# Gated attention written out sequence by sequence, pooled means on four column groups, new orders in the ternary and the low-rank section

## The diff under test

In the ternary section VectorE works on a fourth pair further ahead (`sweep_four`), the Newton steps of the second inverse square root go to GpSimd (`RsqrtPool`) and are needed only at the last scaling; the scale for rounding no longer contains the root. VectorE takes one of the four copies of the turned hidden rows from ScalarE, and TensorE turns the old pair before the next one. In the low-rank section the weights that the first products need are turned first, through four banks, with VectorE taking two of the copies; the other weights are turned inside the second step, and the first products of a pair are moved from the start of the following step to the end of its own. The gated attention is written out over 16 single sequences with up to three sequences of look-ahead; the sigmoid becomes a Tanh on ScalarE with the addition and the factor 0.5 folded into two VectorE operations, so that the addition on GpSimd and the reciprocal over 256 columns go away. The pooled means are made by 16 matmuls of 32 by 256 outputs on four column groups, one copy and two transposes.

```diff
+class RsqrtPool:
...
+        for k in (1, 5, 9):
+            link(k, pool.tensor_tensor(t, h, y, ALU.mult))
+            link(k + 1, pool.tensor_tensor(u, t, y, ALU.mult))
+            link(k + 2, pool.tensor_tensor(t, u, self.c[:, :], ALU.add))
+            link(k + 3, pool.tensor_tensor(y, t, y, ALU.mult))
+        return y
...
+def sweep_four(eng, step):
+
+
+    pairs = [Pair(NS * n, n + 1) for n in range(TURNS)] + [None] * 3
+    step(None, None, None, pairs[0])
+    step(None, None, pairs[0], pairs[1])
+    step(None, pairs[0], pairs[1], pairs[2])
+    with eng.Fori(1, TURNS - 2) as i:
+        step(*(Pair(NS * (i + n), eng.snap(i + n + 1) if n >= 0 else i) for n in (-1, 0, 1, 2)))
+    for n in range(TURNS - 2, TURNS + 1):
+        step(*pairs[n - 1:n + 3])
...
+                    r = rs1.pool(pool, q.v)
...
+                    pool.tensor_tensor(deq[:, 1, :], am_kept[:, :], r, ALU.mult).then_inc(s_dq, 1)
...
+                    if old:
+                        turn_back(old, 0, 0)
+                        turn_back(old, 0, 1).then_inc(s_qT[1][0], 1)
...
+                        turn_back(old, 1, 0).then_inc(s_qT[1][1], 1)
...
-                    if old:
-                        for s in range(NS):
-                            act.wait_ge(s_qT_ps[1][s], old.v)
-                            for m in range(2):
-                                cp = act.activation(hqT[s][:, 4 * m:4 * m + 4, :],
-                                                    T2[s][m][:, :].rearrange("p (c t) -> p c t", c=4),
-                                                    ACT.Identity, bias=g.nmagic[:, 0:1])
-                            cp.then_inc(s_qT[1][s], 1)
...
+                def factor(q, k):
                     t = tmp[:, k, :]
-                    dve.tensor_tensor(t, r, am[:, k, :], ALU.mult).then_inc(s_f1[k], 1)
-                    dve.wait_ge(s_f1[k], v)
-                    dve.tensor_scalar(t, t, 1e-5, 1.0 / QMAX, ALU.max, ALU.mult).then_inc(s_f2[k], 1)
-                    dve.wait_ge(s_f2[k], v)
-                    dve.tensor_scalar(deq[:, k, :], t, wmean[:, k:k + 1], None, ALU.mult).then_inc(s_deq[k], 1)
-                    dve.reciprocal(fac[:, k, :], t).then_inc(s_f3[k], 1)
-                    dve.wait_ge(s_f3[k], v)
-                    dve.tensor_tensor(fac[:, k, :], fac[:, k, :], r, ALU.mult).then_inc(s_fac[k], 1)
-                    dve.wait_ge(s_deq[k], v)
+                    dve.tensor_scalar(t, am[:, k, :], 1e-5 * 1e-5 ** 0.5, 1.0 / QMAX, ALU.max, ALU.mult
+                                      ).then_inc(s_f2[k], 1)
+                    dve.wait_ge(s_f2[k], q.v)
+                    dve.reciprocal(fac[:, k, :], t).then_inc(s_fac[k], 1)
+
+                def dequant(q):
+                    dve.scalar_tensor_tensor(out=deq[:, 0, :], in0=tmp[:, 0, :], scalar=wmean[:, 0:1],
+                                             in1=r0[:, q.pair], op0=ALU.mult, op1=ALU.mult).then_inc(s_deq, 1)
+                    dve.wait_ge(s_deq, q.v)
...
+                def step(old, cur, nxt, far):
                     if cur:
+                        if old:
+                            dve.wait_ge(s_kept, old.v)
                         for s in range(NS):
                             dve.wait_ge(s_gelu[s], cur.v)
                             dve.tensor_reduce(am[:, 1, s:s + 1], hh[s][:, :], AX.X, ALU.max,
                                               apply_absolute_value=True).then_inc(s_am[1][s], 1)
+                        for s in range(NS):
+                            dve.wait_ge(s_am[1][s], cur.v)
+                        if old:
+                            for s in range(NS):
+                                dve.wait_ge(s_scaled[1][s], old.v)
+                        factor(cur, 1)
                     if old:
-                        dve.tensor_copy(deq_old[:, :], deq[:, 1, :]).then_inc(s_dq, 1)
-                        dve.wait_ge(s_dq, old.v)
-                    if cur:
-                        for s in range(NS):
-                            dve.wait_ge(s_am[1][s], cur.v)
-                            dve.wait_ge(s_sq[s], cur.v)
-                        factors(1, rs1.vector(dve, ss[:, :], 1.0 / F, 1e-5, cur.v), cur.v)
+                        dve.wait_ge(s_qT_ps[1][1], old.v)
+                        dve.tensor_scalar(hqT[1][:, 4:8, :], T2[1][1][:, :].rearrange("p (c t) -> p c t", c=4),
+                                          MAGIC, None, ALU.subtract).then_inc(s_qT2, 1)
+                    if far:
+                        for s in range(NS):
+                            if nxt:
+                                dve.wait_ge(s_scaled[0][s], nxt.v)
+                            ln.vector_norm(dve, s, far.b(s))
+                        for s in range(NS):
+                            dve.wait_ge(ln.s_xn[s], far.v)
+                            dve.tensor_reduce(am[:, 0, s:s + 1], ln.xn[s][:, :], AX.X, ALU.max,
+                                              apply_absolute_value=True).then_inc(s_am[0][s], 1)
                     if nxt:
                         take_h(nxt, 0)
                         take_h(nxt, 1)
+                    if far:
+                        for s in range(NS):
+                            dve.wait_ge(s_am[0][s], far.v)
+                        if nxt:
+                            for s in range(NS):
+                                dve.wait_ge(s_h[s][1], nxt.v)
+                        factor(far, 0)
+                        dequant(far)
                     if old:
+                        dve.wait_ge(s_dq, old.v)
                         for s in range(NS):
                             b = old.b(s)
                             dve.wait_ge(s_y[s], old.v)
                             dve.wait_ge(s_bo[s], old.v)
                             dve.scalar_tensor_tensor(out=g.x[:, b, :], in0=T2[s][0][:, 0:D],
-                                                     scalar=deq_old[:, s:s + 1], in1=g.x[:, b, :], op0=ALU.mult,
+                                                     scalar=deq[:, 1, s:s + 1], in1=g.x[:, b, :], op0=ALU.mult,
                                                      op1=ALU.add).then_inc(s_x[s], 1)
                         for s in range(NS):
-                            dve.wait_ge(s_x[s], old.v)
+                            dve.wait_ge(s_x[s], old.v + 1)
                             apart(dve, g)
                             dve.bn_stats(g.stats[:, old.b(s), :], g.x[:, old.b(s), :])
-                sweep_pairs(dve, step)
+                    if cur:
+                        for s in range(NS):
+                            dve.wait_ge(s_sq[s], cur.v)
+                        rs1.vector(dve, ss[:, :], 1.0 / F, 1e-5, cur.v)
+                sweep_four(dve, step)
...
             @block.tensor
             def _(pe):
                 def step(old, cur, nxt):
+                    if old:
+                        for s in range(NS):
+                            pe.wait_ge(s_scaled[1][s], old.v)
+                            pe.wait_ge(s_x[s], old.v)
+                            for f in range(FC):
+                                mm = pe.transpose(T2[s][f // 4][:, f % 4 * P:f % 4 * P + P],
+                                                  hs[s][:, f * P:f * P + P], g.ident[:, :])
+                            mm.then_inc(s_qT_ps[1][s], 1)
...
+        lots += [([w["wi"][:, f + m, c * P:c * P + P] for m in range(4)],
                  wiT[:, c, f * P:(f + 4) * P].rearrange("p (m n) -> p m n", m=4)) for c in range(DC) for f in fours]
+        EARLY = len(lots)
...
+                for n in range(EARLY):
+                    turn_w(n)
+                w_taken(pe, EARLY - 1)
...
+                    if cur and not old:
+                        for n in range(EARLY, len(lots)):
+                            turn_w(n)
+                        w_taken(pe, len(lots) - 1)
+                        for s in range(NS):
+                            first(cur, s)
                     if old:
-                        for s in range(NS):
-                            first(old, s)
                         for s in range(NS):
                             expert(old, s, 0)
...
+                    if cur and old:
+                        for s in range(NS):
+                            first(cur, s)
...
+                def step(n, has):
+                    if has(0):
+                        logits(n)
+                    if has(-1):
+                        mix(n - 1)
+                    if has(2):
+                        turn(n + 2)
+                    if has(1):
+                        query(n + 1)
+                        gate(n + 1)
+                    if has(0):
+                        turn_probs(n)
+                each_step(2, step)
...
+                    if has(1):
+                        act.wait_ge(s_z, n + 2)
+                        act.activation(z[(n + 1) % 2][:, :], z[(n + 1) % 2][:, :], ACT.Tanh, scale=0.5
+                                       ).then_inc(s_tz, 1)
```

(170 more changed lines are left out.)

317 lines of the change are left out of this document (132 added, 185 removed).

## The program it belongs to

```python
x   = x + L1_xattn(layernorm(x), ctx)
x   = x + L1_ffn(layernorm(x));  x = x + L2_xattn(layernorm(x), ctx);  x = x + L2_ffn(layernorm(x))
x   = x + L3_xattn(layernorm(x), ctx);  x = x + L3_ffn(layernorm(x))

def L1_ffn(x):                       # ternary weights, both layers
    def bitlinear(x, w, b):
        xq = act_quant(rmsnorm(x))   # scale = 127 / max|row|, round, clip, divide by the scale
        wq = weight_quant(w)         # scale = 1 / mean|w|, round to -1, 0, 1, divide by the scale
        return xq @ wq.T + b
    return bitlinear(gelu(bitlinear(x, w1, b1)), w2, b2)        # 256 -> 1024 -> 256

def L2_ffn(x):                       # 8 low-rank experts, the two best by token
    scores = softmax(x @ gate_w.T + gate_b);  val_sum = sum of the two best scores
    for e in the two best: out += val_sum * (relu(x @ wi.T + bi + (x @ lora_A[e].T) @ lora_B[e].T) @ wo.T + bo)

def L3_xattn(x, memory):             # gated attention, one head of 256
    normed = rmsnorm(x) * norm_w;  v_pool = concat([normed, memory])      # 128 + 128 keys
    logits = (normed @ q_w.T) @ (v_pool @ k_w.T).T / 16, causal over the first 128 keys
    h_tilde = softmax(logits) @ v_pool
    alpha = sigmoid(x @ gate_w.T + gate_b)
    return (1 - alpha) * x + alpha * h_tilde

def L3_ffn(x):                       # attention whose projections are mixed of 4 experts
    pooled = x.mean(axis=1)          # over the 128 tokens of a sequence
    logits = relu(pooled @ Wg1 + bg1) @ Wg2 + bg2               # top two, softmax: mixing weights
    ...
```

## The kernel as it stood

| what | value |
|---|---|
| time, median of 3 runs | 1306.21 us (1304.42 to 1306.44) |
| profiled execution: its own time / its span | 1306.78 us / 1305.1 us |
| granted TensorE clock, mean | 0.893 of full speed |
| PE (TensorE matmul) busy | 1043.8 us, 80% |
| DVE (VectorE) busy | 944.5 us, 72% |
| ACT (ScalarE) busy | 759.8 us, 58% |
| POOL (GpSimd) busy | 224.5 us, 17% |

### One profiled run, no edit

One profiled execution on the slowest core, in us unless ns is written; L12 is line 12 of the kernel. 1 busy time (PEld: TensorE's weight loads), 2 busy tenths in 40 slices (PEclk: granted clock), 3 DMA queues, 4 the chain that ended last, 5 costly groups with the idle time before them and its releaser, 6 DMA issues. The chain is left out here.

```text
span 1305.1 us, 28371 instructions
## 1 busy us (share of the span) xinstructions
PE 1043.8 (80%) x9218; PEld 855.0 (66%) x9218; DVE 944.5 (72%) x2609; ACT 759.8 (58%) x2808; POOL 224.5 (17%) x326
## 2 busy tenths in 40 slices
PE   4999936579999624547999969999988776688885
PEld 3888723257888413436787858999977676466664
DVE  4888877767887667786777735666657884589994
ACT  2877766767888537776776751211213231488884
POOL 1233200012222000001222200000002210233331
PEclk8999989669999956777999979999998886699998
DMA  7131000000000000004321000000000000000001
GB/s 246 48 117 48 10 0 1 0 13 15 15 12 13 2 0 1 0 0 97 82 77 52 9 1 1 0 0 0 1 17 14 20 16 1 1 2 1 0 0 66
DMA packets 44422, 32.59 MB, mean 25 GB/s; under 512 B 16185, under 2 KB 43457, under 8 KB 44353
## 3 DMA queue, kind: packets, MB, share of 16 engines
q1 hardware_dynamic: 44352, 31.72, 8.1%
HBM read 23.32 MB, written 2.10 MB: 19 GB/s over the span
## 5 line engine op out<-in xcount | busy, mean ns | idle before, releaser
L734 ACT ACTIVATE L1a_pr<-L1a_scores,L1a_nm 128x128 f32<-128x128 f32 x256 | 92.8, 414 | 4.2 <-DVE L1a_nm L805 3.5
L734 ACT ACTIVATE L2a_pr<-L2a_scores,L2a_nm 128x128 f32<-128x128 f32 x256 | 90.6, 391 | 5.9 <-DVE L2a_nm L805 5.9
L734 ACT ACTIVATE L0a_pr<-L0a_scores,L0a_nm 128x128 f32<-128x128 f32 x256 | 90.6, 390 | 4.1 <-DVE L0a_nm L805 4.1
L734 ACT ACTIVATE L3f_pr<-L3f_scores,L3f_nm 128x128 f32<-128x128 f32 x256 | 90.2, 401 | 3.3 <-DVE L3f_nm L805 3.3
L734 ACT ACTIVATION_READ_ACCUMULATOR L1a_pr<-L1a_scores,L1a_nm 128x1 f32 x256 | 64.8, 253 | 0.0
L734 ACT ACTIVATION_READ_ACCUMULATOR L3f_pr<-L3f_scores,L3f_nm 128x1 f32 x256 | 61.9, 242 | 0.0
L1690 ACT COPY L2f_xTb<-L2f_xT 128x256 f32<-128x256 f32 x16 | 6.4, 406 | 93.2 <-PE L2f_inner L1616 93.2
L805 DVE TENSOR_REDUCE L2a_nm<-L2a_scores 128x4 f32<-128x512 f32 x64 | 42.2, 682 | 25.1 <-PE L2a_scores L595 25.1
L1627 PE MATMUL L2f_inner<-L2f_taT,L2f_loraBT 128*128 128x128 f32 x512 | 59.6, 275 | 0.0
L1616 PEld LDWEIGHTS L2f_inner<-L2f_xTb,L2f_wiT 128*128 128x128 f32 x512 | 58.6, 192 | 0.4
L734 ACT ACTIVATION_READ_ACCUMULATOR L2a_pr<-L2a_scores,L2a_nm 128x1 f32 x256 | 58.8, 230 | 0.0
(11 more groups left out here) (551 smaller groups left out, 3166.5 us busy)
## 6 DMA issues: line engine op xcount, KB each, us to landing
setup_ctx_nat<-in_ctx SPq DMA_DIRECT2D x4, 512.0 KB, 5.4
x_all<-in_x SPq DMA_DIRECT2D x1, 2048.0 KB, 12.4
L0a_ctxT<-ctxT_all SPq DMA_DIRECT2D x16, 128.0 KB, 2.0
L_ffn_w<-in_L_ffn_w SPq DMA_DIRECT2D x2, 1024.0 KB, 6.1
L1a_ctxT<-ctxT_all SPq DMA_DIRECT2D x16, 128.0 KB, 2.0
L2a_ctxT<-ctxT_all SPq DMA_DIRECT2D x16, 128.0 KB, 2.0
L3a_mem<-in_ctx SPq DMA_DIRECT2D x16, 128.0 KB, 2.0
out<-x_all SPq DMA_DIRECT2D x1, 2048.0 KB, 7.5
```

The costliest lines, as they stand in the source:

```text
L734: ex = act.activation(pr[q.s][:, j, h, :], S[j][:, h * P:h * P + P], ACT.Exp, bias=nm[q.s][:, j, h:h + 1], scale=-1.0, accum_out=ls[q.s][: ...
```

## Expected

Each section was taken as bounded by its own turn: a dependency chain in the ternary section, VectorE in the gated attention. Gains 25 + 15 + 6 + 1 = 47 us took 1306 to 1259 us, between 1243 and 1280.

## Measured

Change in run time: -6.3%.

The changed kernel takes 1222.68 us (median of 4 runs, 1222.13 to 1223.88) against 1305.87 us: a ratio of 0.9366, 95% interval 0.935 to 0.9382, or 83 us less.

A forecast was written before the change was run, and what follows sets the result against it.

The forecast's parts named there:

- VectorE, busy 88.5 of 100 us, as the bound of a pair's 13.6 us: Gated attention: VectorE's work sets the pair's time; without 3.35 us of reciprocal it needs about 8.7 us.
- TensorE's need, 10.3 us a pair: Gated attention: TensorE, 13.6 x 0.76 = 10.3 us, becomes the bound once VectorE needs only about 8.7 us.
- 1.0 us for handoffs: Gated attention: handoffs between engines, included in the estimate of 11.3 us for two sequences.
- 8 x 2.3 - 3 = 15 us: Gated attention: gain of 2.3 us on each of 8 pairs, less 3 us of longer filling, 15 us.
- turns freed from VectorE's wait for ScalarE's squares: Ternary section: root off the chain, turns from 14.9 to about 11.6 us, 3.3 us by 7.5 turns, 25 us.
- most of TensorE's 7.7 idle us in the first 25 us: Low-rank section's start: moved turning and first products fill most of TensorE's idle time, 6 us; its loop unchanged.
- The forecast of 1 us: Pooled means: a gain of about 1 us, estimated between fewer matmuls and added copies.
- The rival: Gated attention: bare handoffs, 9 us a sequence, lose 35 us; with ternary turns still chained about 1335 us; chance of slower 0.03.

## Afterwards

### Why the prediction was right in direction and too small

The change made the kernel 83 us faster, against 47 us forecast. The main cause of the 83 us is that waits of one engine for another were taken out of the turns of two sections: the gated attention got 37.1 us shorter (117.5 to 80.4) and the ternary section 32.3 us (131.4 to 99.1). The forecast missed 22 us in the first, 7 in the second and 8 in the pooled means.

**What set the old turn of the gated attention was read wrongly.** The prediction took VectorE, busy 88.5 of 100 us, as the bound of a pair's 13.6 us, so that dropping its 3.35 us of reciprocals would shorten the pair. With the new sigmoid alone in the old order of pairs the kernel took 1305.71 us, ratio 0.9998 (0.9984 to 1.0013), and a pair still 13.3 us: VectorE simply waited 2.64 and 1.55 us where the reciprocals had been. The reciprocals had filled a wait inside a ring through VectorE, TensorE and ScalarE, and a busy share of 88% looked like a bound, although VectorE already stood about 0.9 us in each turn for this ring. The new order of single sequences with a look-ahead opened it. With the old sigmoid in the new order the section took 103.2 us, 14.3 less than before; that run also has GpSimd's addition moved behind the norm, a part of the new order. Only there did the reciprocals cost time, 1.45 us a sequence of the 1.75 us that one takes, and dropping them gave another 22.8 us. One at a time from the kernel before, the two parts give 2.2 and 14.3 us, 16.5 in all; together they give 37.1. No run separates the single sequences, the longer look-ahead and the loop written out, which came in one piece.

**The step of the sum that failed is TensorE's need, 10.3 us a pair, plus 1.0 us for handoffs.** That TensorE becomes the bound of the gated attention was right: doing the gate's matmuls twice, 0.86 us a sequence, lengthened each of the 16 by 0.84 us. But two sequences need 8.34 us of it, not 10.3, and the handoffs added nothing: in a steady stretch TensorE is busy 42.00 of 42.00 us. The 10.3 us were busy time at a mean granted clock of 0.89, recorded while TensorE stood and started again in each turn. With the new sigmoid in the old order four gate matmuls took 1.91 us after a wait, at a granted clock of 0.50 (the level of 1.2 GHz), and 1.03 us a little later, at 1.00 (2.4 GHz). In the kernel before, the turning, the first gate and the first query products of a pair add up to 5.3 us by their records, at a granted clock of 0.62; in the steady stretch after, at 1.00, the same products add up to 3.6 us, which is 1.7 of the 2.0 us. A pair is 5.2 us shorter, and over 8 pairs 8 x (13.56 - 8.34) = 41.8 us, less 4.7 us outside the steady turns (9.0 before, 13.7 after, the rest of each section, filling and draining among it), is the 37.1 us. The forecast had 8 x 2.3 - 3 = 15 us.

**The ternary section: the mechanism was right, the start was left out.** The forecast put 25 us on turns freed from VectorE's wait for ScalarE's squares and from the Newton steps of the inverse square root (the root) behind it, 3.3 us in each of 7.5 turns. From the first to the last scaling of the hidden rows, seven turns, the section took 594.0 - 496.1 = 97.9 us before and 561.4 - 489.9 = 71.5 us after: 26.4 us less, 3.8 a turn. With the wait for the squares and the first guess of the root put back in front of the scale, and no operation added, the section went back from 99.1 to 125.7 us. What was left out is the time before the first scaling, 25.2 us before and 19.3 us after. Of these 5.9 us, 3.4 are the first pair's own wait for the root: ScalarE stood 3.43 us in front of its first scaling before, and not at all after. The rest lies in the steps ahead of it, and no run separates its causes.

**The low-rank section got the 6.0 us of the forecast, but for the most part not from the term that was named.** The forecast had the moved work fill most of TensorE's 7.7 idle us in the first 25 us; it stands 5.0 of them after, at a granted clock of 0.86 where it had 0.59. Over the whole section its idle time fell from 205.5 - 196.8 = 8.7 to 199.5 - 192.5 = 7.0 us, which is 1.7 of the 6.0 us. The other 4.3 us are busy time, for the same matmuls (1450 and 1449 records), at a mean granted clock of 0.98 in place of 0.96; behind the first 25 us of the section both kernels run at 1.00. The forecast named the low clock at the start but had no term for it, so its size came out by luck. No run separates the order of the weights there from the copies that VectorE took over.

**The pooled means were never read.** The forecast of 1 us weighed fewer matmuls against added copies without looking at the one line that says what they took: 13.79 us, at a granted clock of 0.50, with nothing else running. They take 3.64 us after, on four column groups. With all of them on one column group they took 9.44 us and the section 22.3 us in place of 16.7, so the groups are worth 5.6 of the 9.2 us. On one group the granted clock rose from 0.50 within the products, and fewer and narrower products at the clock of before are not shown to gain anything.

**The rival, that bare handoffs of single sequences would take 9 us each, was far off:** a sequence takes 4.17 us, because each engine works on a different sequence and TensorE no longer stands between them (42.00 of 42.00 us busy).

### What to carry to other kernels

An engine that is busy 90% of a turn is not its bound if some of that work stands where it would otherwise wait: ask of each operation what the engine would do at that moment without it, and follow the turn as a ring from one pair's norm to the next. Take an engine's need from a stretch where it runs without a gap at full clock, not from its busy time in a stretch where it keeps stopping, and read the long single lines of every section that a change names, however small the section looks. When a change has two parts, price them together: here the new sigmoid shortened its section by 2.2 us alone, with no change in the time, and by 22.8 us in the new order. A forecast that comes out in its sum is still to be checked term by term: the low-rank section's 6 us came mostly with a higher clock at its start, for which the forecast had no term.

### What the runs showed of the hardware

An operation of VectorE with two inputs in on-chip memory and an addition on GpSimd got into each other's way. The operation nm, which scales the normed rows by the root and the norm weights, took 0.48 us by itself and 1.05 us beside a GpSimd addition of 0.72 us, and the section lost 6.4 us to it. The Trainium skill, page "SBUF — State Buffer", section "Who interferes with whom", says that a VectorE instruction with two inputs there contends with a GpSimd instruction that reads from it, over a port pair that is an exclusive lock and goes to the one that issues first. That nm grows by 0.57 us, most of the 0.72 us, while the addition keeps its length, agrees with a lock. Which of the two issued first no run here shows: by the records nm started 0.04 us before the addition, and it was nm that grew.

Four matmuls of 32 output rows each, on the four column groups, ran in the time of one: 32 records took 3.64 us at a granted clock of 0.50, in 8 steps of four whose weight loads are 0.43 us apart, while on one group single records came 0.43 us apart at the same clock. The Trainium skill, page "TensorE: Matmul & The Clock Gate", section "Part 3: Packing small matmuls — row/col tiling", describes this as tiles of one array that work at the same time; the trace agrees.
